# Splitting the experts' weights once, ahead of their stage, and taking their down product in three fp32r products

**Trace summary.** How to read it: one execution, slowest core, us unless ns; L and a number is a source line. 1 busy time by engine, 2 the same in 40 slices (tenths; PEclk the granted TensorE clock), 3 DMA queues, 4 the chain that set the end, 5 groups by cost and what they waited for, 6 DMA issues and landing times.

```text
span 1191.1 us, 24236 instructions
## 1 busy us (share of the span) xinstructions
PE 1128.1 (95%) x7883; PEld 954.6 (80%) x7883; DVE 884.1 (74%) x2014; ACT 812.5 (68%) x2283; POOL 728.9 (61%) x784
## 2 busy tenths in 40 slices
PE   8899999999989999999998899987999999998996
PEld 7788888888877888888877677777878888887875
DVE  5888888889863667666676688876778788945795
ACT  6888787878833655555555488883477888645884
POOL 4799889989750224234263677662268777753665
PEclk9999999999999999999999899998999999999999
DMA  7001000000102000000020124521343332321001
GB/s 285 1 19 32 19 32 18 13 18 18 19 1 71 1 2 1 1 2 1 2 89 19 63 81 133 237 76 36 91 99 47 52 54 46 54 45 63 1 20 53
DMA packets 40381, 57.06 MB, mean 48 GB/s; under 512 B 8432, under 2 KB 35056, under 8 KB 38608
## 3 DMA queue, kind: packets, MB, share of 16 engines
q1 hardware_dynamic: 31536, 45.43, 11.4%
q0 software_dynamic: 8736, 10.25, 5.4%
HBM read 43.93 MB, written 11.74 MB: 47 GB/s over the span
## 4 chain that ended last, share of the span: by engine, by line
PE 42%; issue 8%; ACT 7%; DVE 6%; POOL 5%; DMA 2%; POOLq 0%; ACTq 0%; DVEq 0%
PE bank L44 6%; PE bank L46 6%; PE bank L45 6%; PE bank L1811 5%; ACT x_prob L1401 4%; PE bank L847 2%; PE bank L875 2%; PE bank L858 2%; PE bank L1495 2%; PE bank L1511 1%; PE bank L154 1%; PE bank L1441 1%; PE bank L1803 1%; PE bank L2330 1%; POOL a_prob L1019 1%
## 5 line engine op out<-in xcount | busy, mean ns | idle before, releaser
L911 ACT ACTIVATE a_prob<-a_prob,a_neg_max 128x128 f32<-128x128 f32 x256 | 99.7, 391 | 116.6 <-DVE a_neg_max L957 116.6
L510 DVE SCALAR_TENSOR_TENSOR ssm_conv<-bank,conv_w,ssm_conv 128x508 f32<-128x508 f32 (+2 forms) x240 | 160.6, 732 | 13.3 <-ACT ssm_conv L400 13.3
L1019 POOL TENSOR_TENSOR a_prob<-a_prob,a_inv 128x512 f32<-128x512 f32 x64 | 66.6, 1041 | 138.8 <-DVE a_inv L962 138.8
L2029 DVE TENSOR_TENSOR e_w_lo<-expert_raw,e_w_hi 128x512 fp32r<-128x512 f32 x156 | 100.4, 685 | 23.9 <-ACT e_w_hi L1904 20.0
L674 POOL TENSOR_TENSOR ssm_u_lo<-ssm_conv,ssm_u_hi 128x512 fp32r<-128x512 f32 x80 | 101.5, 1293 | 23.7 <-ACT ssm_conv L410 23.7
L44 PE MATMUL bank<-w_out_hi,ssm_u_hi 128*128 128x256 f32 x320 | 92.5, 289 | 3.4 <-POOL ssm_u_lo L674 3.4
L1401 ACT ACTIVATE x_prob<-bank,x_neg_max 128x128 f32<-128x128 f32 x256 | 89.7, 401 | 6.7 <-DVE x_neg_max L1378 6.7
L1904 ACT ACTIVATE e_w_hi<-expert_raw 128x512 fp32r x156 | 89.1, 624 | 7.5 <-issue 5.2
L1283 POOL TENSOR_TENSOR x_prob<-x_prob,x_inv 128x512 f32<-128x512 f32 x64 | 66.9, 1052 | 40.4 <-DVE x_inv L1382 39.9
L46 PE MATMUL bank<-w_out_hi,ssm_u_lo 128*128 128x256 f32 x320 | 90.3, 282 | 0.0
L45 PE MATMUL bank<-w_out_lo,ssm_u_hi 128*128 128x256 f32 x320 | 90.0, 281 | 0.0
(11 more groups left out here) (370 smaller groups left out, 3613.1 us busy)
## 6 DMA issues: line engine op xcount, KB each, us to landing
expert_raw<-in_experts_laid SPq DMA_DIRECT2D x8, 1536.0 KB, 7.8
attn_raw<-in_attn_w_laid SPq DMA_DIRECT2D x1, 4096.0 KB, 17.9
w_in_raw<-in_L_attn_in_proj_w SPq DMA_DIRECT2D x5, 640.0 KB, 5.6
w_out_raw<-in_L_attn_out_proj_w SPq DMA_DIRECT2D x5, 512.0 KB, 3.9
x_res<-in_x SPq DMA_DIRECT2D x4, 512.0 KB, 5.5
x_res<-in_x SPq DMA_DIRECT2D x1, 2048.0 KB, 8.6
x_context<-in_ctx_t_laid SPq DMA_DIRECT2D x8, 256.0 KB, 3.7
z_rows<-x_kept_next_z SPq DMA_DIRECT2D x8, 256.0 KB, 2.3
```

The lines of the kernel that those rows point to most:

```text
L510: op = dve.scalar_tensor_tensor(out=acc, in0=xs, scalar=conv_w[:, c, TAPS - 1 - back:TAPS - back], in1=acc, op0=ALU.mult, op1=ALU.add)
L911: e = act.activation(prob[:, m % 4, i, :], prob[:, m % 4, i, :], ACT.Exp, bias=neg_max[:, m % 4, i:i + 1], accum_out=total[:, m % 4, i:i + 1])
L1019: pool.tensor_tensor(prob[:, t % 4, :, :], prob[:, t % 4, :, :], inv[:, t % 4, :].unsqueeze(2).broadcast_to([P, 4, P]), ALU.mult).then_inc ...
L2029: dve.tensor_tensor(w_lo[:, i, k, :], W[:, bass.ds(at + ((GATE_AT, UP_AT)[i] + k * FFN), FFN)], w_hi[:, i, k, :].bitcast(F32), ALU.subtrac ...
```

**Timings so far.**

| | before |
|---|---|
| time, median of 3 runs | 1193.34 us (1191.15 to 1196.29) |
| span of the profiled execution; its own time | 1191.1 us; 1191.15 us |
| TensorE, VectorE, ScalarE, GpSimd busy | 95%, 74%, 68%, 61% |
| moved by the DMA engines | 57.06 MB, mean 48 GB/s |
| busy in 355 to 500 us (self-attention), of 145 us: PE, DVE, ACT, POOL | 143.61, 85.98, 77.56, 40.68 us |
| busy in 870 to 1090 us (experts), of 220 us: PE, DVE, ACT, POOL | 214.81, 172.29, 158.92, 155.24 us |
| DMA engines' busy share, 870 to 1090 us | 0.31, at 55 GB/s |
| experts' split: ACT copy L1904, DVE subtract L2029 | 156 of each, 624 ns and 685 ns |
| the same kind of subtract on POOL, 128x512 (L674) | 1293 ns |

**Computes.**

```python
logits_BSE = jnp.einsum('BSD,DE->BSE', x, router_kernel_DE)
probs_BSE = jax.nn.softmax(logits_BSE.astype(jnp.float32), axis=-1)
weights_BSK, indices_BSK = jax.lax.top_k(probs_BSE, TOP_K)
norm_weights_BSK = jax.nn.softmax(weights_BSK, axis=-1)
...
gating_BSEF = jnp.einsum('BSD,EDF->BSEF', x, kernel_gating_EDF)
act_BSEF = jax.nn.silu(gating_BSEF)
up_BSEF = jnp.einsum('BSD,EDF->BSEF', x, kernel_up_EDF)
fuse_BSEF = act_BSEF * up_BSEF
down_BSED = jnp.einsum('BSEF,EFD->BSED', fuse_BSEF, kernel_down_EFD)
out_BSD = jnp.einsum('BSED,BSE->BSD', down_BSED, full_weights_BSE)
```

**Patch.** Forty-eight pieces of 512 columns (six for each expert) are loaded during self-attention's ticks 8 to 47, copied to a high half by ScalarE, subtracted to a low half by GpSimd, and both halves are stored to DRAM. Gate's and up's halves are loaded to SBUF during cross-attention (16 MB against 12 MB of raw weights before) and stay there. Down's two halves (1 MB) are loaded for every tile into one of two buffers, and down becomes three products. The copies of the turned `h` become a copy on ScalarE and a subtract on VectorE; the per-tile splits of the weights are gone. To make room, half of x is loaded after the last piece is stored, the context streams through four rows, and its results go to DRAM and come back in the second layer.

```diff
+    def pieces_at(m):
+        return [c for c in range(PIECES) if HALF_TICKS + c * 5 // 6 == m]
+
+    def sync(sp):
+        def load_piece(c):
+            e, i = divmod(c, PIECES_EACH)
+            sp.dma_start(split_raw[:, c % 2, :], io["experts_laid"][e][:, i * BANK:(i + 1) * BANK]).then_inc(pieces_loaded[c % 2], 16)
...
+        for c in range(PIECES):
...
+            sp.wait_ge(piece_low, c + 1)
+            sp.dma_start(store[:, HI, at], split_hi(c).bitcast(F32)).then_inc(pieces_stored[c % 2], 16)
+            sp.dma_start(store[:, LO, at], split_lo[:, c % 2, :].bitcast(F32)).then_inc(pieces_stored[c % 2], 16)
+            if c + 2 < PIECES:
+                load_piece(c + 2)
+        for stored in pieces_stored:
+            sp.wait_ge(stored, 16 * PIECES)
+        sp.dma_start(X[:, EARLY_ROWS:, :], io["x"][EARLY_ROWS:].rearrange("b t d -> t b d")).then_inc(rest_loaded, 16)
...
+            for c in pieces_at(m):
+                act.wait_ge(pieces_loaded[c % 2], 16 * (c // 2) + 16)
+                if c >= 2:
+                    act.wait_ge(pieces_stored[c % 2], 32 * (c // 2))
...
+                act.activation(split_hi(c), split_raw[:, c % 2, :], ACT.Copy).then_inc(piece_high, 1)
             following(act, m)
...
+            for c in pieces_at(m):
+                pool.wait_ge(piece_high, c + 1)
+                pool.tensor_tensor(split_lo[:, c % 2, :], split_raw[:, c % 2, :], split_hi(c).bitcast(F32),
+                                   ALU.subtract).then_inc(piece_low, 1)
...
+                if b == EARLY_ROWS:
+                    pool.wait_ge(rest_loaded, 16)
...
+        def load_resident(e, half):
+            sp.dma_start(mem[("experts_hi", "experts_lo")[half]][:, e, :].bitcast(F32), mem["wide_rows"][e][:, half, :]).then_inc(
+                mem["expert_loaded"][e], 16)
...
+        def load_down(t):
+            if t >= 2:
+                sp.wait_ge(down_ready, t - 1)
+            e = sp.value_load(expert_no[0:1, t:t + 1], min_val=0, max_val=EXPERTS - 1)
+            sp.dma_start(down_w[:, t % 2, :, :].bitcast(F32), down_rows[bass.ds(e, 1)].rearrange("e p a n -> p (e a) n")).then_inc(
+                down_loaded[t % 2], 16)
...
+        for t in range(SLOT_TILES + 1):
+            if 2 <= t < SLOT_TILES:
+                load_down(t)
+            if t < PAIRS:
+                load_context_pair(t)
+            if C_TURN + 1 <= t < C_TURN + 1 + SEQS:
+                store_context(t - C_TURN - 1)
+            if C_TURN - 3 <= t < C_TURN - 3 + SEQS:
+                load_context_row(t - C_TURN + 3)
...
             for k in range(KD):
-                pe.wait_ge(w_split[i], t * KD + k + 1)
                 mm = product(pe, bank[:, :], [x[:, t % 2, k, :] for x in (rows_hi, rows_lo)],
-                             [x[:, i, k, :] for x in (w_hi, w_lo)], k == 0, k == KD - 1)
+                             [x[:, :, :].rearrange("p e n -> p (e n)")[:, bass.ds(at + (start + k * FFN), FFN)] for x in wide_w],
+                             k == 0, k == KD - 1)
...
-        def down(t, at):
-            pe.wait_ge(ht_copied, t + 1)
+        def down(t):
+            pe.wait_ge(down_loaded[t % 2], 16 * (t // 2) + 16)
+            pe.wait_ge(ht_low, t + 1)
...
-                mm = pe.matmul(Y, h_t[:, t % 2, f, :], W[:, bass.ds(at + (DOWN_AT + f * D), D)],
-                               start=(f == 0), stop=(f == KF - 1))
+                mm = product(pe, Y, [x[:, t % 2, f, :] for x in (h_hi, h_lo)],
+                             [down_w[:, t % 2, half, f * D:(f + 1) * D] for half in (HI, LO)], f == 0, f == KF - 1)
...
-        def split_high(t, at, i):
-            if t >= 1:
-                act.wait_ge((gate_ready, up_ready)[i], t)
-            for k in range(KD):
-                act.activation(w_hi[:, i, k, :], W[:, bass.ds(at + ((GATE_AT, UP_AT)[i] + k * FFN), FFN)],
-                               ACT.Copy).then_inc(hi_ready[i], 1)
...
-        def split_low(t, at, i, k):
-            dve.wait_ge(hi_ready[i], t * KD + k + 1)
-            dve.tensor_tensor(w_lo[:, i, k, :], W[:, bass.ds(at + ((GATE_AT, UP_AT)[i] + k * FFN), FFN)],
-                              w_hi[:, i, k, :].bitcast(F32), ALU.subtract).then_inc(w_split[i], 1)
+        def h_rest(t):
+            dve.wait_ge(ht_high, t + 1)
+            dve.tensor_tensor(h_lo[:, t % 2, :, :], turned_h(t), h_hi[:, t % 2, :, :].bitcast(F32),
+                              ALU.subtract).then_inc(ht_low, 1)
```

More of the change, by code:

```diff
@@ L726, in chunks_of @@
     return [x[:, i, :].rearrange("p (k n) -> p k n", k=chunks) for x in pair]
+EXPERTS = 8
+FFN = 512
+KF = FFN // P
+GATE_AT, UP_AT = 0, KD * FFN
+WIDE_COLS, DOWN_COLS = 2 * KD * FFN, KF * D
+PIECES_EACH, WIDE_PIECES = (WIDE_COLS + DOWN_COLS) // BANK, WIDE_COLS // BANK
+PIECES = EXPERTS * PIECES_EACH
+EARLY_ROWS = 8
+RESIDENT_EARLY = 5
 HEADS = 16
@@ L777, in stage_self_attention @@
     z_ready, zg_ready, shifted, x_ready = sem("z_ready"), sem("zg_ready"), sem("shifted"), sem("x_ready")
+    split_raw, split_lo = mem["split_raw"], mem["split_lo"]
+    split_hi = lambda c: ACT_T[HI][:, c % 2, 0:BANK]
+    sem2 = mem["used_again"]
+    pieces_loaded, pieces_stored = ([sem2(f"{name}{i}") for i in range(2)] for name in ("pieces_loaded", "pieces_stored"))
+    piece_high, piece_low, rest_loaded = sem2("piece_high"), sem2("piece_low"), sem2("rest_loaded")
+    of_pieces = [*pieces_loaded, *pieces_stored, piece_high, piece_low, rest_loaded]
     HALF_TICKS = 2 * GS
@@ L806, in split_at @@
         return unit if early or not unit or unit[0] < TICKS // 2 - 2 else None
+    def pieces_at(m):
[4 more added lines that the diff above has]
+            sp.dma_start(split_raw[:, c % 2, :], io["experts_laid"][e][:, i * BANK:(i + 1) * BANK]).then_inc(pieces_loaded[c % 2], 16)
+        sp.dma_start(X[:, 0:EARLY_ROWS, :], io["x"][0:EARLY_ROWS].rearrange("b t d -> t b d")).then_inc(mem["attn_ln_loaded"], 16)
+        sp.wait_ge(prob_ready, 1)
+        for c in range(2):
+            load_piece(c)
+        for c in range(PIECES):
+            e, i = divmod(c, PIECES_EACH)
+            store = mem["wide_rows"][e] if i < WIDE_PIECES else mem["down_rows"][e]
+            at = slice(i * BANK, (i + 1) * BANK) if i < WIDE_PIECES else slice((i - WIDE_PIECES) * BANK, (i - WIDE_PIECES + 1) * BANK)
+            sp.wait_ge(piece_low, c + 1)
[6 more added lines that the diff above has]
+        sp.dma_start(X[:, EARLY_ROWS:, :], io["x"][EARLY_ROWS:].rearrange("b t d -> t b d")).then_inc(rest_loaded, 16)
     def jobs_at(m):
@@ L1073 @@
 DVE_COPIES = (2,)
[L1077 to L1082, removed]
+KEPT_LOW = (("logit", [P, SEQS, EXPERTS], F32), ("iota", [P, SEQS, EXPERTS], F32), ("nought", [P, D], F32), ("ones", [P, P], F32),
+            ("earlier", [P, P], BF16), ("ones_bf", [P, P], BF16), ("lane", [P, P], BF16))
+KEPT_HIGH = (("next_z", [P, 2, D], F32), ("next_t", [P, KD, 2 * P], F32), ("router", [P, KD * EXPERTS], F32),
+             ("either", [P, SEQS + 1, EXPERTS], BF16), ("before_e", [P, EXPERTS, EXPERTS], F32), ("fills", [P, SEQS], F32),
+             ("lane_no", [P, 8], F32), ("spare", [P, 8], F32), ("tile_start", [P, SLOT_TILES + 1], F32),
+             ("seq_no", [P, CHOICES * SEQS], F32), ("columns", [P, 13, SEQS], F32))
+COLUMNS = ("l1", "l2", "sum", "p1", "p2", "at1", "at2", "below", "e2", "e", "gap", "w1", "w2")
 EARLY = 2
@@ L1140, in stage_cross_attention @@
     wk, wv, wq, wo = (t.rearrange("p (k n) -> p k n", k=KD) for t in (w[:, 0, :], w[:, 1, :], w[:, 2, :], w_o[:, :]))
[L1141 to L1144, removed]
+    kept = mem["kept"] = {"ranked": ranked}
+    for name, shape, dt in KEPT_LOW:
+        kept[name] = sb(low, "kept_" + name, shape, dt)
+    sb(low, "rest_3", [P, ACT_T_COLS - 26 * D - 6 * SEQS - OCT * P - KEPT_LOW_COLS])
+    wide_hi = mem["experts_hi"] = high.enter_context(nc.sbuf_tensor("experts_hi", [P, EXPERTS, WIDE_COLS], F32R))
+    with nc.sbuf_tensor("experts_lo", [P, EXPERTS, WIDE_COLS], F32R) as wide_lo:
+        mem["experts_lo"] = wide_lo
+    sb(high, "early_lo", [P, RESIDENT_EARLY * WIDE_COLS])
+    prob, prob_t = sb(high, "prob", [P, 2, TILES, 4, P]), sb(high, "prob_t", [P, 2, TILES, 4, P])
+    for name, shape, dt in KEPT_HIGH:
         if name == "next_t":
@@ L1222, in sync @@
             if G >= 3:
-                mem["load_expert"](sp, G - 3)
-        for e in range(PAIRS - 3, EXPERTS):
-            mem["load_expert"](sp, e)
+                load_resident(G - 3, HI)
+                load_resident(G - 3, LO)
+        for e in range(RESIDENT_EARLY, EXPERTS):
+            load_resident(e, HI)
         sp.wait_ge(nought_ready, 1)
@@ L1232, in sync @@
             store_rows(G)
+        for ready in pt_ready:
+            sp.wait_ge(ready, SEQS)
+        for e in range(RESIDENT_EARLY, EXPERTS):
+            if e == EXPERTS - 1:
+                sp.wait_ge(ot_ready, SEQS)
+            load_resident(e, LO)
     def gpsimd(pool, steps):
@@ L1577, in stage_experts @@
```

(133 more changed lines are left out.)

125 lines of the change are left out of this document (47 added, 78 removed).

**Effect.** New time over old: 1.0584, so slower.

The changed kernel takes 1264.98 us (1260.65 to 1266.11, 4 runs) against 1194.82 us for the kernel before (median of 4 runs beside it): a ratio of 1.0584, 95% interval 1.0557 to 1.0610, or 70 us slower. The page of the changed kernel: the span, the busy times, the DMA packets and the queue of the ordinary transfers.

The account below looks back on a forecast made before the run. TensorE was taken to bound self-attention and the experts' tiles, with the stream-slowed additions then setting the tile's pace. Terms: 1193 + 27 + 4 - 8 = 1216 us; predicted 1212 us, range 1172 to 1255.

Parts of the forecast that it names:

- TensorE sets the pace of the experts' stage: Experts' stage: one tile takes 5.38 us from down to down, 1.73 us of it the fp32 down.
- the three products save at most 0.29 us a tile: Experts' down: twelve matmuls take 1.44 us, saving 11 us over 39 tiles, not all attainable because GpSimd is close behind.
- The stream makes each addition into DRAM about 1.6 us longer: Experts' stage: 1 MB loads per tile slow the additions into x_rows; tile 6.1 us, +27 us over 39 tiles.
- GpSimd's added subtracts and ScalarE's copies fit in their idle time: Self-attention, taken as bound by TensorE: this added work fits in idle time, with no cost put on it.
- the late half of x costs 4 us: Self-attention: the late load of half of x makes GpSimd wait once, put at 4 us.
- The start of the experts' stage gains 8 us: Start of the experts' stage: the first split and the burst of context loads go away, -8 us.
- The rival that the prediction named: Experts' stage: additions stay under 5 us, tile 5.1 us, kernel 1178 us; faster by over 0.5% given 0.37.

**Why the prediction was wrong: the direction held, the size did not.**

The forecast was 1212 us, range 1172 to 1255 us, and slower with a chance of only 0.50; the kernel takes 1264.98 us. The main causes, each shown by leaving it out: the stream of down's halves costs 51.6 us (1264.98 us to 1213.35 us with down loaded for two tiles only), and GpSimd's 48 subtracts in self-attention, with the waits that stand ahead of them, cost 22.8 us (1213.35 us to 1190.58 us with these left out too; the kernel before stood at 1194.63 and 1193.44 us beside these two). What is left of the change is worth 3 us, 1190.58 against 1193.44 us. The forecast's terms add up to 1216 us, 49 us too few. By the stages of the traces about 24 us of that lie in self-attention, 17 us in the experts' stage, and 7 us between the two.

- **TensorE sets the pace of the experts' stage, and the three products save at most 0.29 us a tile.** Right. With the stream nearly gone the tiles take 4.96 to 5.1 us instead of 5.17 to 5.38 us, and the stage 209.4 us instead of 219.5 us, nearly the 11 us that were hoped for, with the lost splits in it. The true fp32 down took 1.73 us for four products of 256 columns, 0.43 us each; an fp32r product of the same size comes every 0.12 us. The Trainium skill, page "FP8 and Floating Point Precision", section "TensorE Precision Notes", says that true fp32 takes four passes through the array; the two distances, a ratio of 3.6, come near to that.
- **The stream makes each addition into DRAM about 1.6 us longer, and the additions, one after the other, set the pace: a tile of 6.1 us, +27 us in all.** The stream was the cause, and the single addition was sized rightly: it lands 5.4 us after its issue with the stream and 3.9 us without it (medians). The term was mis-sized, and its path held for about half of the tiles: GpSimd waited for the addition before in 19 of 39, and in 18 for a tile's result. The tiles take 6.34 us on average, against 5.22 us before, and the stage 43.6 us more. Part of the shortfall is in the sum itself: it counted from 5.38 us, the pace of the tiles that also turn context; from the mean of 5.22 us a tile of 6.1 us is about 34 us more, not 27 us. Three things were not in it. The gathers slow down as well (4.3 us at the median and 7.5 us at the longest, against 2.8 us without the stream), and they are issued from the queue of instructions that the slow additions hold; TensorE waited 18.1 us for gathered rows, up to 3.9 us at a time, and only 3.0 us for down's halves themselves. No run parts the slow gathers from the additions ahead of them. The context's stores were queued behind 1 MB each: ScalarE waited 46.7 us for them; issued ahead of that load they cost 8.6 us less in all, and left out 15 us less. And TensorE's granted clock was 0.94 over the stage, against 1.00 before. The Trainium skill, page "DMA: Bandwidth & Descriptors", section "Issuing engines are not separate DMA queues", says that transfers from all issuing engines run on the same 16 DMA engines and interleave; the slower additions, from GpSimd's queue, beside a stream from SP's, agree.
- **GpSimd's added subtracts and ScalarE's copies fit in their idle time and cost nothing; the late half of x costs 4 us.** This is the step that failed: the stage lost 28.2 us. The late half of x was not it: GpSimd waited 6.8 us for it once, and with subtracts and transfers left out, but the late load kept, the stage lost 1.6 us. The subtracts were put at nothing, and the only row on the idle time was a sum over the stage (GpSimd busy 40.68 of 145 us). But the ticks with pieces were from 2.5 to 5.7 us long before the change, and TensorE takes the probabilities one tick after GpSimd makes them. For two ticks with a norm in them GpSimd has two probabilities of 1.04 us and 2.74 us of norm; 2.4 pieces of 1.28 us make that 7.9 us (an estimate from these rows), more than the 7.7 us of the shortest such pairs. The subtract also waits for a copy that ScalarE makes late in its tick (GpSimd waited 88.3 us for these copies, 40 times), and the norm and the next probabilities stand behind both: TensorE, whose products had no such wait before, waited 20.0 us for them. With the pieces' transfers left out the stage still lost 19.6 us; with the subtracts left out, 3.1 us.
- **The start of the experts' stage gains 8 us.** From cross-attention's last exponential to the first tile's result it was 52.5 us and is 49.9 us: 2.6 us. The first split was gone, but the burst of transfers was replaced and not lost: beside the first two loads of down and other loads the first three gathers took 7.4 to 7.8 us, against 8.08 us before.

The rival that the prediction named, a stream whose large packets let the small transfers through so that the additions stay under 5 us, was ruled out by the same pair of landings, 5.4 us against 3.9 us.

What stays open: in the two runs without subtracts and with two loads of down the second layer took 120.3 us instead of 115.8 us, which ate half of the experts' gain. The context comes back from DRAM there (4 MB). But it comes back in the changed kernel too, where the layer took 116.8 us; the granted clock over the layer was 0.99 there and 0.96 in the two runs, which is an estimated 3 to 4 us of the difference. What made TensorE wait there first, no run separated.

**What to carry to other kernels.**

Price a new stream by the small transfers that share its engines, and by who waits for them in order: here 1 MB a tile added 1.5 us to a transfer that the next gathers stood behind, slowed those gathers too, and cost 51.6 us where the stage without it gained 10 us. Idle time is room for more work only in the tick in which it lies: an engine busy for 40.68 of 145 us had no room for 1.28 us more where its result was wanted a tick later. Such work may do better behind the tick's urgent result, and on an engine that need not wait for another's late instruction; an order of that kind was not tried here.

**What the runs showed of the hardware.**

TensorE's granted clock fell after waits. In the changed kernel's experts' stage TensorE had stood 3.08 us for a tile's gathered rows, until 925.08 us. Soon after, its clock was at the lower of its two levels, 1.2 GHz, and down's products came 0.21 us apart instead of 0.12 us (timeline, then the window: length, busy us of PE, PEld, DVE, ACT and POOL, granted clock, DMA share, GB/s; last the window of the whole stage):

```profile
926.59 0.41 PE L44 MATMUL bank<-e_down_w,e_h_hi 128*128 128x256 f32 x1
926.80 0.41 PE L45 MATMUL bank<-e_down_w,e_h_hi 128*128 128x256 f32 x1
...
926.30:929.50 3.20, 3.20 (x12) 2.72 (x11) 1.00 (x5) 0.47 (x1) 1.65 (x3) 0.50 0.64 113
883.00:1146.00 263.00, 223.39 (x1285) 188.80 (x1285) 94.07 (x203) 93.81 (x206) 140.38 (x122) 0.94 0.78 222
```

Means between the two levels are mixtures of both. The stage had 1.00 before, and 1.00 again with the stream nearly gone. A wait for a transfer is thus paid a second time in slower products: 0.06 of 263 us, about 16 us by estimate and at most, are a part of the 51.6 us that no run measured alone. The same shows in self-attention, 0.97 from 385 to 700 us of the changed kernel against 1.00 before: an estimated 9 us, which with the 20.0 us that TensorE waited for GpSimd's probabilities make about the 28.2 us lost.

The clock was below 1.00 also at the start of the second layer in the run with two loads of down and neither subtracts nor transfers in self-attention. TensorE was busy for 14.66 of 20 us while the context came back, with the DMA engines at 0.90, and the mean clock was 0.89 in the next 20 us, with the DMA engines at 0.13 (columns as above):

```profile
1060.00:1080.00 20.00, 14.66 (x99) 12.82 (x98) 7.51 (x32) 7.38 (x16) 3.32 (x12) 0.94 0.90 278
1080.00:1100.00 20.00, 18.32 (x93) 14.94 (x91) 8.98 (x35) 11.29 (x31) 6.98 (x16) 0.89 0.13 45
```

Gathers beside the stream of 1 MB loads were slowed, not stopped: 4.3 us at the median and 7.5 us at the longest, against 2.8 us without it. The context's stores, issued behind 1 MB in one queue, made ScalarE wait 46.7 us; issued ahead of it, none of that wait was left.
